# Keys of four tiles ahead of any values in the opening, and the signs and job sums at other places

### What is the reference?

```python
xn = _layernorm(x)                        # x: 4 x 4096 x 2048, f32
k = xn @ Wk.T + bk; v = xn @ Wv.T + bv    # 4 heads of 128
q = xn @ Wq.T + bq                        # 16 heads of 128
sq, sk = elu(q) + 1, elu(k) + 1
kv = einsum('bhsd,bhse->bhde', sk, v); k_sum = sk.sum(axis=2)
attn = (sq @ kv) / (sq . k_sum + 1e-6)
s = attn @ Wo.T
hidden = relu((xn @ sign(up_weight).T) * up_scale)
g = silu((hidden @ sign(down_weight).T) * down_scale * output_scale)
y = x + s * g
```

### What was edited?

In stage one the first four tiles go through transposes and keys one after another, then the values of these four, partly into two other PSUM banks; four buffers hold their elu + 1. From the fifth tile on the order is keys then values again, with the norm two tiles ahead of the keys in the programs of DVE and ACT. The loads of the value weights wait for the third tile of x, and the loads of x wait for other pieces of the weights. The places of the job signs (ACT), job sums (DVE) and job stores move in all stages; two early signs of the up weights move, and the last product waits for its mixed inputs piece by piece.

```diff
-JOBS_AT_TILE = [3, 6, 10, 13, 17, 20, 24]
+JOBS_AT_TILE = [5, 8, 12, 15, 18, 21, 24]
...
+NFIRST = 4
...
+        sk_first = [at(128 + i, 1024, BF16) for i in range(NFIRST)]
+
+        def sk(st):
+            return sk_first[st] if st < NFIRST else sk_t[st % 2]
...
 
+        def v_bank(st):
+            return PS[2 + st // 2] if st < NFIRST and st % 2 == 1 else ps_v
...
                     e.wait_ge(fm_s, st - 1)
+                if st == NFIRST + 1:
+                    e.wait_ge(vt_s, NFIRST)
                 for dc in range(DC):
                     mm = e.transpose(ps_tr[st % 2][:, dc * 128:(dc + 1) * 128],
...
-            for st in range(NSUB):
-                if 1 <= st < NSUB - 1:
-                    transposes(st + 1)
+            def keys(st):
                 xd = xn_dst(st)
...
                                   start=(dc == 0), stop=(dc == DC - 1))
                 mm.then_inc(kps_s, 1)
-                if st == 0:
-                    transposes(1)
-                if st >= 1:
+
+            def values(st):
+                xd = xn_dst(st)
+                if st > NFIRST:
                     e.wait_ge(vt_s, st)
+                elif st >= 2:
+                    e.wait_ge(vt_s, st - 1)
                 for dc in range(DC):
                     if st == 0 and dc % 4 == 0:
                         e.wait_ge(wv_in[dc // 4], 16)
-                    mm = e.matmul(ps_v[:, :], xd[:, dc, :], wvb[:, dc * KD:(dc + 1) * KD],
+                    mm = e.matmul(v_bank(st)[:, :], xd[:, dc, :], wvb[:, dc * KD:(dc + 1) * KD],
                                   start=(dc == 0), stop=(dc == DC - 1))
                 mm.then_inc(vps_s, 1)
-                if st >= 1:
-                    kv_sum(st - 1)
+
+            for st in range(NFIRST):
+                transposes(st)
+                keys(st)
+            for st in range(NFIRST):
+                values(st)
+                if st >= 2:
+                    kv_sum(st - 2)
+            transposes(NFIRST)
+            kv_sum(NFIRST - 2)
+            for st in range(NFIRST, NSUB):
+                if st + 1 < NSUB:
+                    transposes(st + 1)
+                keys(st)
+                values(st)
+                kv_sum(st - 1)
 
             def query_unit(a):
...
                 banks = group(1, 1, 6)
                 e.wait_ge(wl_in, 16 * PU)
-                e.wait_ge(ml_s, PU)
                 e.wait_ge(dv_s, 32 * 3 + 20)
                 for t in range(4):
                     for u in range(PU):
+                        if t == 0:
+                            e.wait_ge(ml_s, u + 1)
                         acts = mix_last[u].rearrange("p (k t) -> p k t", k=4)
                         for kk in range(4):
...
             e.memset(ceps5[:], 1e-5).then_inc(ones_s, 1)
             e.memset(ceps6[:], 1e-6).then_inc(ones_s, 1)
-            ln_stats(0)
-            ln_shift(0)
-            to_features(0)
-            for st in range(1, 3):
-                ln_stats(st)
-                ln_shift(st)
-            for st in range(NSUB):
+            def key_bank(st):
                 p = st % 2
-                if st + 1 < NSUB:
-                    to_features(st + 1)
...
                 e.tensor_tensor(kb[p], ps_k[:, :], bk_bc, ALU.add).then_inc(kb_s, 1)
                 e.wait_ge(kb_s, st + 1)
                 e.tensor_scalar_min(ke[p], kb[p], 0.0).then_inc(kneg_s, 1)
-                if st + 3 < NSUB:
-                    ln_shift(st + 3)
-                for ago, k in ((3, 0), (4, 2), (5, 3)):
+
+            def key_sum(st):
+                p = st % 2
+                e.wait_ge(ke_s, st + 1)
+                if st >= NFIRST + 2:
+                    e.wait_ge(kv_s, st - 1)
+                e.scalar_tensor_tensor(sk(st), kb[p], 0.0, ke[p],
+                                       ALU.max, ALU.add).then_inc(sk_s, 1)
+
+            def value_bank(st):
+                e.wait_ge(vps_s, st + 1)
+                if st >= 2:
+                    e.wait_ge(kv_s, st - 1)
+                e.tensor_tensor(v_t[st % 2], v_bank(st)[:, :], bv_bc, ALU.add).then_inc(vt_s, 1)
+
+            ln_stats(0)
+            ln_shift(0)
+            to_features(0)
+            for st in range(NFIRST):
+                if st + 1 < NFIRST:
+                    ln_stats(st + 1)
+                    ln_shift(st + 1)
+                key_bank(st)
+                key_sum(st)
+                if st + 1 < NFIRST:
+                    to_features(st + 1)
+            value_bank(0)
+            value_bank(1)
+            ln_stats(NFIRST)
+            ln_shift(NFIRST)
+            value_bank(2)
+            value_bank(3)
+            to_features(NFIRST)
+            ln_stats(NFIRST + 1)
+            ln_shift(NFIRST + 1)
+            for st in range(NFIRST, NSUB):
+                if st + 1 < NSUB:
+                    to_features(st + 1)
+                if st + 2 < NSUB:
+                    ln_stats(st + 2)
+                key_bank(st)
+                if st + 2 < NSUB:
+                    ln_shift(st + 2)
+                for ago, k in ((4, 0), (5, 1), (6, 3)):
                     if st - ago in JOBS_AT_TILE:
                         job_sum(JOBS_AT_TILE.index(st - ago), k)
-                e.wait_ge(ke_s, st + 1)
-                if st >= 2:
-                    e.wait_ge(kv_s, st - 1)
-                e.scalar_tensor_tensor(sk_t[p], kb[p], 0.0, ke[p],
-                                       ALU.max, ALU.add).then_inc(sk_s, 1)
-                e.wait_ge(vps_s, st + 1)
-                e.tensor_tensor(v_t[p], ps_v[:, :], bv_bc, ALU.add).then_inc(vt_s, 1)
-                if st - 3 in JOBS_AT_TILE:
-                    job_sum(JOBS_AT_TILE.index(st - 3), 1)
+                key_sum(st)
+                value_bank(st)
                 if st - 5 in JOBS_AT_TILE:
-                    job_sum(JOBS_AT_TILE.index(st - 5), 4)
+                    job_sum(JOBS_AT_TILE.index(st - 5), 2)
+                if st - 6 in JOBS_AT_TILE:
+                    job_sum(JOBS_AT_TILE.index(st - 6), 4)
...
                 if u == 0:
                     e.wait_ge(du_s, CU + QU + 3 * PU)
+                    e.wait_ge(mix_s, 152)
...
                     if K + 2 < ENDS[c]:
                         act_mix(c, K + 2)
-                    block_sums(c, K)
                     if c == 1 and K >= CU - 2 * PU:
                         mix_for_last(K % PU)
+                    block_sums(c, K)
                     if c == 0 and K == CU - 2:
...
-            for st in range(3):
+            ln_rstd(0)
+            ln_apply(0)
+            for st in range(NFIRST):
+                if st + 1 < NFIRST:
+                    ln_rstd(st + 1)
+                    ln_apply(st + 1)
+                e.wait_ge(kneg_s, st + 1)
+                e.activation(ke[st % 2], ke[st % 2], AF.Exp).then_inc(ke_s, 1)
+            for st in range(NFIRST, NFIRST + 2):
                 ln_rstd(st)
                 ln_apply(st)
-            for st in range(NSUB):
-                if st + 3 < NSUB:
-                    ln_rstd(st + 3)
+            for st in range(NFIRST, NSUB):
+                if st + 2 < NSUB:
+                    ln_rstd(st + 2)
                 e.wait_ge(kneg_s, st + 1)
                 e.activation(ke[st % 2], ke[st % 2], AF.Exp).then_inc(ke_s, 1)
-                if st + 3 < NSUB:
-                    ln_apply(st + 3)
+                if st + 2 < NSUB:
+                    ln_apply(st + 2)
                 for half in range(2):
-                    if st - 2 - half in JOBS_AT_TILE:
-                        job_sign(JOBS_AT_TILE.index(st - 2 - half), half)
+                    if st - 3 in JOBS_AT_TILE:
+                        job_sign(JOBS_AT_TILE.index(st - 3), half)
...
-                if n == 1:
-                    sign(c, 4)
-                    sign(c, 5)
                 if 1 <= n and n + 2 < NPAIR:
...
-                if c == 0 and n == 2:
-                    job_sign(JUP, 0)
-                for half in range(2):
-                    if c == 0 and n >= 2 and n - 1 - half in JOBS_AT_PAIR:
-                        job_sign(JUP + JOBS_AT_PAIR.index(n - 1 - half), half)
+                if c == 0 and n - 2 in JOBS_AT_PAIR:
+                    job_sign(JUP + JOBS_AT_PAIR.index(n - 2), 1)
                 if c == 1 and n in (3, 4):
...
+                if c == 0 and n - 1 in JOBS_AT_PAIR:
+                    job_sign(JUP + JOBS_AT_PAIR.index(n - 1), 0)
+                if n == 0:
+                    sign(c, 4)
+                    sign(c, 5)
 
...
-                    if m - 3 - half in JOBS_AT_OUT:
-                        job_sign(JWO + JOBS_AT_OUT.index(m - 3 - half), half)
-                if m >= NWO - 2:
-                    sign(0, m - NWO + 2)
-            sign(0, 2)
-            sign(0, 3)
+                    if m - 4 - half in JOBS_AT_OUT:
+                        job_sign(JWO + JOBS_AT_OUT.index(m - 4 - half), half)
+                if 56 <= m < 60:
+                    sign(0, m - 56)
...
```

(32 more changed lines are left out.)

### What did one profiled run look like?

One profiled execution on the slowest core, in us unless ns is written; L12 is line 12 of the kernel. 1 busy time (PEld: TensorE's weight loads), 2 busy tenths in 40 slices (PEclk: granted clock), 3 DMA queues, 4 the chain that ended last, 5 costly groups with the idle time before them and its releaser, 6 DMA issues.

```text
span 2368.5 us, 32440 instructions; the slowest of 8 cores (2348.2 to 2368.5 us)
## 1 busy us (share of the span) xinstructions
PE 2294.9 (97%) x11136; PEld 1056.3 (45%) x11136; DVE 1213.9 (51%) x1779; ACT 874.0 (37%) x995; POOL 177.2 (7%) x326
## 2 busy tenths in 40 slices
PE   4999999999999999999999999999999999999998
PEld 2544444444444444444444444444444444444443
DVE  3777746664123355555543563636544444356365
ACT  2444436654331566666501010036555551000001
POOL 0000101110110011111100000010000000000000
PEclk8999999999999999999999999999999999999999
DMA  8687737775889789888554454678864425345435
GB/s 198 185 177 189 147 56 111 119 120 95 146 164 230 146 163 175 154 144 136 108 182 113 123 166 129 222 163 167 166 125 85 85 55 176 113 120 152 142 84 183
DMA packets 155870, 338.50 MB, mean 143 GB/s; under 512 B 15296, under 2 KB 72640, under 8 KB 145216
## 3 DMA queue, kind: packets, MB, share of 16 engines
q0 software_dynamic: 58368, 151.02, 39.2%
q1 hardware_dynamic: 95472, 177.25, 24.7%
q10 hardware_dynamic: 1872, 8.17, 1.1%
HBM read 383.56 MB, written 74.45 MB: 193 GB/s over the span
## 4 chain that ended last, share of the span: by engine, by line
PE 80%; DMA 8%; DVE 6%; ACT 3%; issue 2%; SPq 0%; POOL 0%; DVEq 0%; ACTq 0%; POOLq 0%
PE psc L581 31%; PE psc L451 29%; PE psc L437 9%; DMA sS<-big 4%; PE psc L541 4%; DVE bn L651 2%; PE ps_k L411 2%; PE ps_v L421 2%; DMA big<-wv_cm 1%; PE psc L596 1%; DMA big<-sS 1%; DVE big L668 1%; DMA ring<-up_pre 1%; ACT ring L1114 1%; ACT big L1061 1%
## 5 line engine op out<-in xcount | busy, mean ns | idle before, releaser
L451 PE MATMUL psc<-big 128*128 128x512 bf16 x2560 | 565.9, 380 | 12.0 <-ACT big L1155 9.8
L581 PE MATMUL psc<-ring 128*128 128x512 fp8e4 x2432 | 526.2, 379 | 0.0
L451 PEld LDWEIGHTS psc<-big 128*128 128x128 bf16 x2560 | 250.4, 98 | 317.1 <-issue 18.0
L581 PEld LDWEIGHTS psc<-ring 128*128 128x128 bf16 x2432 | 238.0, 98 | 286.9
L1114 ACT ACTIVATE ring<-ring 128x2048 bf16<-128x2048 bf16 x128 | 238.5, 1909 | 28.0 <-DMA ring<-up_pre 27.9
L451 PE MATMUL psc<-big,ring 128*128 128x512 bf16 x1024 | 233.0, 381 | 2.7 <-ACT ring L1114 2.7
L774 DVE TENSOR_TENSOR big<-ring 128x1024 bf16<-128x1024 bf16 x320 | 203.2, 687 | 45.8 <-ACT ring L1114 21.1
L437 PE MATMUL psc<-big,ring 128*128 128x512 bf16 x1024 | 226.2, 379 | 0.0
L581 PE MATMUL psc<-ring,big 128*128 128x512 fp8e4 x1024 | 222.3, 379 | 0.0
L1121 ACT ACTIVATE big<-big,os_bc 128x512 f32<-128x512 f32 x64 | 42.7, 715 | 448.5 <-DVE big L866 448.5
L451 PEld LDWEIGHTS psc<-big,ring 128*128 128x128 bf16 x1024 | 100.5, 98 | 124.9 <-issue 5.3
(11 more groups left out here) (93 smaller groups left out, 1963.4 us busy)
## 6 DMA issues: line engine op xcount, KB each, us to landing
ring<-up_pre POOLq DMA_DIRECT2D x128, 512.0 KB, 10.1
ring<-dS SPq DMA_DIRECT2D x216, 256.0 KB, 3.1
big<-dn_pre POOLq DMA_DIRECT2D x20, 1024.0 KB, 10.9
big<-x_own SPq DMA_DIRECT2D x16, 1024.0 KB, 8.7
big<-x_oth SPq DMA_DIRECT2D x16, 1024.0 KB, 8.5
big<-x_own SPq DMA_DIRECT2D x64, 256.0 KB, 6.1
y<-big SPq DMA_DIRECT2D x64, 256.0 KB, 4.8
ring<-dn_pre POOLq DMA_DIRECT2D x12, 1024.0 KB, 10.2
```

What stands on the lines that cost most here:

```text
L451: mm = e.matmul(bank[:, :], weights[:, w_col + dc * 128:w_col + (dc + 1) * 128], acts[:, start_col + dc * step:start_col + dc * step + 512 ...
L581: mm = e.matmul(banks[t][:, :], acts[:, kk, t * 128:(t + 1) * 128], dslot[dpos(K)][:, kk * 512:(kk + 1) * 512], start=(u == 0 and kk == 0) ...
```

### How fast was the old version?

| | |
|---|---|
| median of 3 runs | 2367.61 us |
| the profiled execution, its own time | 2370.09 us |
| its span on the slowest core | 2368.5 us |
| PE busy | 2294.9 us (97%) |
| DVE busy | 1213.9 us (51%) |
| ACT busy | 874.0 us (37%) |
| chain that ended last, share of PE, DMA, DVE, ACT | 80%, 8%, 6%, 3% |

### What was predicted before the run?

PE was taken to set stage one's pace, until rounds through the norm last 9.13 us against its 8.13. Terms: 27 - 11 + 8 - 9 = +15 us, or 2382; predicted 2381 us, 8 times in 10 between 2360 and 2398.

### Faster or slower?

Slower: a run takes 0.79% more time than it did.

The changed kernel takes 2391.40 us (median of 8 runs) against 2374.38 us of the kernel before (8 runs); the ratio is 1.0079, with a 95% interval of 1.0049 to 1.0109. In the profiled executions the median of the eight core spans goes from 2358.3 to 2380.5 us (+22).

What follows compares the result with a forecast made beforehand.

Steps and rivals of the forecast that it cites:

- The closed ring: Stage one: the next transposes wait for the norm two tiles ahead; rounds of 9.13 us against PE's 8.13, costing 27 us.
- Job sums hidden: Stage one, seven tiles with job sums: slack in the longer round hides their waits, giving back 11.2 us.
- The opening: Start of stage one: fifth and sixth norms come late, so the fifth tile's keys start near 84, 8 us lost.
- The later stages: Up stage: 7 of 9.8 us of PE waits behind job signs given back; some 2 us more before the last product.
- The other way to the end: Stage one: norm fits in PE's 8.13 us, keys fill the opening's idle PE, 10 us earlier; 2347 us; no chance given.

### Why was the forecast right in direction and 10 us low?

The forecast was 2381 us, slower by about 14, between 2360 and 2398. Measured were 2391.4 us against 2374.4 of the kernel before, 0.8% more by the ratio of runs. The main cause of the loss is that the norm runs two tiles ahead of the keys instead of three: with three tiles ahead put back, and nothing else, six of the eight cores reach the queries at 312.7 to 316.0 us instead of 343.6; the two others lose 27 us to a granted clock of 0.81, and the two of ten runs without such cores take 2360.6 and 2361.0 us.

**The closed ring: right, mechanism and size.** Transposes, copy, statistics, key bank, shift and norm follow one another, and the next transposes need that very norm. Forecast was a round of 9.13 us over PE's 8.13, 27 us in all. Measured were 9.22 us, and 9.29 in the last eleven rounds; the 25 rounds from the seventh tile's transposes to the last take 231.2 us where PE's own round of 8.12 us would make 203.1, which is 28 us. PE waits for the norm 26 times for 0.97 us.

**Job sums hidden: right in sign, too small, and for another reason.** The forecast gave back 11.2 us, the waits on DVE's value bank. The 25 rounds that at 8.125 us make 203.1 us took 218.9 before on core 4, so the tiles with jobs cost 15.8 us, of which PE's wait rows hold 10.5. Its granted clock was 0.97 from 90 to 200 us before, and 0.99 to 1.00 after: a wait row does not hold the slower products behind the wait (5.30 us instead of 3.62 for the values that waited 2.17 us). The reason given, the slack of the ring, was wrong. With three tiles ahead PE has no slack left, and there are still no such waits; the new places of signs and sums hide them. Before, DVE's first sum of each job waited up to 4.5 us for ACT's sign; now the sign is made a tile earlier and no such wait is left. With the norm two ahead and signs and sums at their old places, the tiles with jobs took up to 12.5 us a round instead of 9.22, and the kernel was 2.2% slower than before (interval 1.2 to 3.2%). So the two parts of the change pull in opposite directions, and the second covers part of the loss of the first.

**The opening: the step that was mis-sized.** The forecast lost 8 us there: the fifth tile's keys near 84 instead of 76. On the core that it was read from (core 3) these keys start at 86.45, and the seventh tile's transposes 13.0 us later than before (83.30 to 96.25); the median over the cores is 14.1 us, and core 4 loses 17.4. The first part came as forecast: four tiles of keys one at a time, keys to 62 us, values to 76, the fifth and sixth norm behind the values. About half of the 5 us that the sum missed on that core is clock: PE stands idle for 7.8 us (7.92 on core 4), then the granted clock is 0.63 from 84.7 to 92 us (0.57 from 85 to 92 on core 4), a mean between the two levels of 1.2 and 2.4 GHz, and the transposes and keys there take 2.6 us longer. A wait of 0.6 us for the seventh norm and norms some 2 us later than forecast make the rest; the round behind the gap took 11.5 us instead of 8.12. With the two norms taken earlier in the programs of DVE and ACT the queries start about 10 us sooner, which shows that most of this loss lies in where these programs have the two norms; some 4 us of it remain, and no run shows their cause.

**The later stages: right in sign, half the size.** The forecast was 9 us: 7 of the 9.8 us that PE waited for ACT behind job signs in the up stage, and 2 before the last product. From the queries on, the median core gains 4.9 us (2041.7 to 2036.8). With these moves alone the ratio to the kernel before was 0.9977, with an interval that includes no change. The wait for ACT behind the job signs fell to 1.1 us on four cores, but the four others, the slowest among them, still wait 6.1 to 8.0 us; before, it was 3.5 to 9.8 us on all eight. The wait before the last product fell only from 2.7 to 2.0 us on the average core. Why four cores keep their waits is open.

Together, by core medians: ring 28, jobs -16, opening 14, later stages -5, about +21 us, against +22 between the median core spans. The forecast's terms were 27, -11, +8, -9. The too small opening and the too large gain later, some 10 us, are partly made up by the too small gain on the job sums, 5 us: that the total came as close as it did is in part luck. The medians of the runs differ by 17 us only, since pairs of cores lose clock in some runs of the kernel before.

**The other way to the end,** that the norm would fit within PE's round of 8.13 us and the opening would gain 10 us, failed on both counts: the round took 9.22 us, and the opening lost 14.

### What carries over to other kernels?

When a loop over engines that each run their own program in order is given one tile less of lead, add up the ring from one product to the next, copy, statistics and release times included, and compare it with the busy round of the limiting engine: here 9.22 against 8.12 us, known from durations alone. A step that has to wait for another engine costs more in such a ring. Where DVE's job sums waited for ACT's signs, the seven jobs cost 16 us with three tiles of lead and 31 us with two; with the signs made a tile earlier the same sums cost nothing that the rounds show, with either lead. Filling an idle opening with products that are ready gained nothing here, since the idle time only moved further on; with the two norms earlier in the programs of the feeding engines it moved less, and the opening still ended 4 us later than before.

### What did the runs show of the hardware that was not expected?

With no gap left in PE's work in stage one, single pairs of cores fell to a granted clock of 0.81: with three tiles ahead, cores 0 and 1 of one run for about 150 us (core 0 from 96 to 254 us), with rounds of 9.81 us instead of 8.12, while core 2 ran at 1.00. That lies between the two levels of 1.2 and 2.4 GHz. On core 0 the clock had been 0.50 after a stretch of little work, was 0.99 from 92 to 96 us, 0.81 from then to 254 us, and 0.98 to 1.00 behind that, with PE busy throughout. Of the runs that the comparisons use, the changed kernel showed no core under a mean of 0.990, and with early norms none under 0.992; with three tiles ahead, eight of ten runs had pairs of cores near 0.98. That the short gaps of the closed ring keep the clock up is thus a guess from these counts, not shown: the kernel with the norm two ahead alone has gaps too, and fell to 0.81 where its stage one ends.

The Trainium skill, page "TensorE: Matmul & The Clock Gate", section "Seeing it yourself", tells of a peak-current limiter that takes a whole die to 13/16 of the clock once three of its cores run dense matmuls, and holds it there while the load lasts. The 0.81 of this trace agrees with 13/16. The rest does not agree with it: here cores 0 and 1 fell while cores 2 and 3 of the same die, under the same load, stayed at 0.99 to 1.00, the two came back to 0.97 or more with PE still busy, and all eight cores of the changed kernel run their products at a mean of 0.99 or more. A whole die did fall in four other runs on record (three of the kernel before, one with the early norms), whose four cores have means of 0.82 to 0.84.
